# Attention and FP4 feed-forward block on eight cores: the last quantization pass on GpSimd, the rounding difference in bf16, and eight token units quantized during attention

**Trace summary.** One profiled execution on the slowest core, in us unless ns is written; L12 is line 12 of the kernel. 1 busy time (PEld: TensorE's weight loads), 2 busy tenths in 40 slices (PEclk: granted clock), 3 DMA queues, 4 the chain that ended last, 5 costly groups with the idle time before them and its releaser, 6 DMA issues.

```text
span 1344.8 us, 18840 instructions; the slowest of 8 cores (1339.0 to 1344.8 us)
## 1 busy us (share of the span) xinstructions
PE 1016.1 (76%) x6074; PEld 430.7 (32%) x6074; DVE 1062.3 (79%) x1252; ACT 699.1 (52%) x776; POOL 283.9 (21%) x279
## 2 busy tenths in 40 slices
PE   1256667688686767687776747999999999999993
PEld 0123222222222222222222213444444444444441
DVE  4765328988989898989989858999999977777771
ACT  1344459889797979799797922222222212221120
POOL 2354212233333333333333330000000000000000
PEclk9777979999898989999898969999999999999997
DMA  7644183343334434444434332232333222222211
GB/s 230 231 158 145 65 151 105 94 105 101 95 102 103 103 102 103 110 105 103 100 92 93 97 67 73 58 85 84 85 84 85 85 63 62 69 83 75 71 53 45
DMA packets 171552, 131.81 MB, mean 98 GB/s; under 512 B 144704, under 2 KB 145856, under 8 KB 171456
## 3 DMA queue, kind: packets, MB, share of 16 engines
q1 hardware_dynamic: 159088, 104.97, 29.9%
q0 software_dynamic: 12368, 25.63, 7.2%
HBM read 88.76 MB, written 12.71 MB: 75 GB/s over the span
## 4 chain that ended last, share of the span: by engine, by line
PE 34%; DVE 32%; issue 20%; ACT 8%; POOL 1%; DMA 1%; SPq 1%; DVEq 1%; ACTq 0%; POOLq 0%
DVE win L725 7%; DVE win L727 7%; PE psC L538 7%; PE psC L587 6%; DVE bm L704 6%; PE psS L567 6%; PE psS L570 6%; ACT P L674 6%; PE psS L509 3%; PE psS L453 3%; DVE rcp L710 3%; DVE scl L707 3%; DVE win L841 2%; PE psC L580 1%; DMA xr<-x_tok 1%
## 5 line engine op out<-in xcount | busy, mean ns | idle before, releaser
L674 ACT ACTIVATE P<-psS,negB 128x1024 bf16<-128x1024 f32 x512 | 517.7, 1160 | 67.0 <-PE psS L511 66.6
L538 PE MATMUL psC<-P,latN 128*64 128x512 bf16 x2048 | 281.9, 395 | 148.4 <-ACT P L674 86.2
L687 ACT ACTIVATE gs<-psS 128x512 f32<-128x512 f32 x96 | 53.8, 561 | 332.7 <-PE psS L570 292.8
L388 POOL TENSOR_TENSOR Mb<-win 128x1024 bf16<-128x1024 f32 (+1 forms) x72 | 133.5, 1854 | 411.2 <-DVE wqo L732 380.4
L538 PEld LDWEIGHTS psC<-P,latN 128*64 128x64 bf16 x2048 | 115.4, 111 | 315.2 <-issue 277.3
L567 PE MATMUL psS<-WgT,xqT 128*128 128x512 bf16 (+1 forms) x768 | 172.3, 368 | 44.4 <-DVE win L841 27.4
L570 PE MATMUL psS<-WuT,xqT 128*128 128x512 bf16 (+1 forms) x768 | 171.5, 367 | 0.0
L725 DVE SCALAR_TENSOR_TENSOR win<-Mb,win 128x1024 f32<-128x1024 bf16 (+1 forms) x132 | 155.3, 1177 | 18.6 <-ACT Mb L641 18.2
L727 DVE SCALAR_TENSOR_TENSOR win<-Mb,win 128x1024 f32<-128x1024 bf16 (+1 forms) x132 | 155.3, 1177 | 14.8 <-DVE win L725 1.4
L712 DVE SCALAR_TENSOR_TENSOR win<-win,rcp 128x1024 f32<-128x1024 f32 (+1 forms) x132 | 155.6, 1179 | 13.8
L509 PE MATMUL psS<-qT,latT 64*128 64x512 bf16 x512 | 155.3, 383 | 9.5 <-ACT P L674 8.9
(11 more groups left out here) (77 smaller groups left out, 725.2 us busy)
## 6 DMA issues: line engine op xcount, KB each, us to landing
xr<-x_tok SPq DMA_DIRECT2D x16, 1024.0 KB, 5.8
win<-Wg SPq DMA_DIRECT2D x22, 512.0 KB, 3.8
win<-Wu SPq DMA_DIRECT2D x22, 512.0 KB, 3.8
Wq_f<-Wq SPq DMA_DIRECT2D x4, 2048.0 KB, 15.7
win<-Wd SPq DMA_DIRECT2D x16, 512.0 KB, 3.9
xo<-x_tok POOLq DMA_DIRECT2D x16, 512.0 KB, 3.7
o_out<-xo POOLq DMA_DIRECT2D x16, 512.0 KB, 2.9
win<-x_tok SPq DMA_DIRECT2D x12, 512.0 KB, 4.2
```

The lines of the kernel that those rows point to most:

```text
L538: mm = e.matmul(psC[a * 64:(a + 1) * 64, n * 512:(n + 1) * 512], latN[:, w0:w0 + 64], P[(2 * g + a) % 4][:, c * 512:(c + 1) * 512], start= ...
L674: e.activation(out=P[(2 * g + a) % 4][:, :], in_=psS[ev % 3][:, :], func=AF.Exp, bias=negB[:, h:h + 1], scale=SCALE).then_inc(s_exp, 1)
```

**Timings so far.**

| what | value |
|---|---|
| median time | 1349.35 us (two runs, 1347.68 to 1351.02) |
| time of the profiled execution | 1346.34 us |
| its span on the slowest core | 1344.8 us |
| TensorE busy | 1016.1 us (76%) |
| VectorE busy | 1062.3 us (79%) |
| ScalarE busy | 699.1 us (52%) |
| GpSimd busy | 283.9 us (21%) |
| VectorE busy from 400 to 845 us | 383.92 of 445 us |
| ScalarE busy from 400 to 845 us | 344.74 of 445 us |
| TensorE busy from 1000 to 1345 us | 313.92 of 345 us |
| VectorE busy from 1000 to 1345 us | 261.24 of 345 us |
| exponentials (line 674) | 512, mean 1160 ns |
| issue of a transposing store (line 262) at 793.21 us | 1.20 us |

**Reference program.**

```python
def fp4_quant_dequant(x):
    xb = x.reshape(shape[:-1] + (shape[-1] // BLOCK, BLOCK))
    scale = jnp.max(jnp.abs(xb), axis=-1, keepdims=True) / 6.0
    scale = jnp.maximum(scale, jnp.float32(1e-12))
    xn = xb / scale
    idx = jnp.searchsorted(_MID, jnp.abs(xn))
    q = _GRID[idx] * jnp.sign(xn) * scale        # grid 0, .5, 1, 1.5, 2, 3, 4, 6
    return q.reshape(shape)

xn = _layernorm(x)
q = xn @ Wq.T;  kv = xn @ Wkv_down.T;  k = kv @ Wk_up.T;  v = kv @ Wv_up.T
attention = softmax(q k^T / 16) v @ Wo.T
h = silu(fp4_linear(xn, w_gate)) * fp4_linear(xn, w_up)      # 1024 -> 2816
x = x + attention + fp4_linear(h, w_down)                    # 2816 -> 1024
```

**Modification.** The multiplication by the scale moves from VectorE to GpSimd (`rescale`), in every stage. The second rounding pass writes its difference as bf16 into the buffer of the squares instead of as f32 into the input buffer, so the sign is moved into the division (`-SHRINK`). The scale is made by another instruction (a scalar_tensor_tensor with a broadcast constant instead of a tensor_scalar), and it has three buffers instead of two. Eight token units move from the feed-forward stage into attention, so that attention has 80 units instead of 72, and the first twelve of them are tokens. Their layer norm after the load moves from VectorE to GpSimd. In the feed-forward stage a unit is finished before the next begins, where before the rounding of one unit followed the division of the next; the first two loads of quantized tokens are issued earlier.

```diff
-X_ATT = [0, 1, 3, 4]
-X_FFN = [5, 7, 8, 9, 11, 12, 13, 15]
+X_ATT = [0, 1, 3, 4, 5, 7, 8, 9, 11, 12, 13, 15]
...
             def load(k):
-                e.wait_ge(s_qo, k - 2)
+                e.wait_ge(s_q, k - 2)
...
             def put(k):
...
-                e.wait_ge(s_qo, k + 1)
+                e.wait_ge(s_f, k + 1)
...
                 if k == UNIT_OF[("d", 0, 0)]:
                     e.wait_ge(s_sco, event(VO_AT[3]) + 1)
+                    load_xqT(0)
                 put(k)
                 if k + 3 < KF:
                     load(k + 3)
-            load_xqT(0)
...
+            def rescale(k):
+                F = UNITS[k][3]
+                NB = F // 16
+                dst, done, before = out_of(k)
+                e.wait_ge(s_q, k + 1)
+                if before:
+                    e.wait_ge(done, before)
+                e.tensor_tensor(out=dst[:, 0:F].rearrange("p (b w) -> p b w", w=16),
+                                in0=Mb[k % 2][:, 0:F].rearrange("p (b w) -> p b w", w=16),
+                                in1=scl[k % 3][:, 0:NB].unsqueeze(2).broadcast_to([128, NB, 16]),
+                                op=ALU.mult).then_inc(s_f, 1)
...
+            def load_normal(k):
+                t = UNITS[k][1]
+                e.wait_ge(d_win[k % 3], 16 * (loads_before(k) + 1))
+                e.tensor_scalar(out=win[k % 3][:, :], in0=win[k % 3][:, :], scalar1=rstd[:, t:t + 1],
+                                scalar2=nmr[:, t:t + 1], op0=ALU.mult, op1=ALU.add).then_inc(s_xn, 1)
+            load_normal(KA)
+            load_normal(KA + 1)
             for it in range(16):
                 for step, k in enumerate(att_units(it)):
...
                     square(k)
+                    if k > KA:
+                        rescale(k - 1)
+                    if UNITS[k + 2][0] == "x":
+                        load_normal(k + 2)
+            rescale(KF - 1)
...
-                v.tensor_scalar(out=sc, in0=bm[:, 0:NB], scalar1=6e-12, scalar2=1.0 / (6.0 * GRID),
-                                op0=ALU.max, op1=ALU.mult).then_inc(s_dv, 1)
+                v.scalar_tensor_tensor(out=scl[k % 3][:, 0:NB], in0=bm[:, 0:NB], scalar=6e-12,
+                                       in1=sixth[:, 0:1].broadcast_to([128, NB]), op0=ALU.max,
+                                       op1=ALU.mult).then_inc(s_dv, 1)
...
-                v.scalar_tensor_tensor(out=b, in0=M, scalar=KADD, in1=b, op0=ALU.add, op1=ALU.subtract).then_inc(s_dv, 1)
-                v.wait_ge(s_dv, dv.up())
-                v.scalar_tensor_tensor(out=dst[:, 0:F].rearrange("p (b w) -> p b w", w=16),
-                                       in0=b.rearrange("p (b w) -> p b w", w=16), scalar=-1.0,
-                                       in1=scl[k % 2][:, 0:NB].unsqueeze(2).broadcast_to([128, NB, 16]),
-                                       op0=ALU.mult, op1=ALU.mult).then_inc(s_qo, 1)
+                v.scalar_tensor_tensor(out=Mb[k % 2][:, 0:F], in0=Mb[k % 2][:, 0:F], scalar=KADD,
+                                       in1=win[k % 3][:, 0:F], op0=ALU.add, op1=ALU.subtract).then_inc(s_q, 1)
...
             for it in range(16):
                 for k in att_units(it):
...
-                    to_grid(k)
+                    block_max(k)
+                    inverted = block_inverse(k, block_scale(k))
                     if k > KA:
-                        from_grid(k - 1)
+                        round_off(k - 1, round_up(k - 1))
+                    to_unit(k, inverted)
...
             for k in range(KF, NU):
...
-                to_grid(k)
-                if k > KF:
-                    from_grid(k - 1)
-                if kind == "h" and g0 == 0 and t >= 2:
+                block_max(k)
+                to_unit(k, block_inverse(k, block_scale(k)))
+                if g0 == 0 and t >= 2:
                     add(t - 2)
+                round_off(k, round_up(k))
```

More of the change, by code:

```diff
@@ L49 @@
     UNITS += [("h", _t, c0, cl) for c0, cl in HGR]
-    if _t < len(X_FFN):
-        UNITS.append(("x", X_FFN[_t], 0, D))
 NU = len(UNITS)
@@ L169, in build_program @@
     eps = at("eps", [128, 1], F32, R5)
+    sixth = at("sixth", [128, 1], F32, R5 + 1472)
     negB = at("negB", [128, 8], F32, R5 + 32)
@@ L173, in build_program @@
     bm = at("bm", [128, 64], F32, R5 + 320)
-    scl = [at(f"scl{i}", [128, 64], F32, R5 + 576 + 256 * i) for i in range(2)]
+    scl = [at(f"scl{i}", [128, 64], F32, (R5 + 576, R5 + 832, R2 + 16384)[i]) for i in range(3)]
     rcp = at("rcp", [128, 64], F32, R5 + 1088)
@@ L201, in build_program @@
     s_sco, s_exp, s_av, s_ev, s_rec, s_ctx = [sem(n) for n in ("sco", "exp", "av", "ev", "rec", "ctx")]
-    s_dv, s_w, s_mp, s_ma, s_qo = [sem(n) for n in ("dv", "w", "mp", "ma", "qo")]
+    s_dv, s_w, s_mp, s_ma, s_q, s_f, s_xn = [sem(n) for n in ("dv", "w", "mp", "ma", "q", "f", "xn")]
     s_gu, s_sil, s_h, s_dn, s_out = [sem(n) for n in ("gu", "sil", "h", "dn", "out")]
@@ L314, in _ @@
                 put(k)
-                if k + 3 < NU and UNITS[k + 3][0] == "x":
-                    load(k + 3)
                 if kind == "h" and c0 == HGR[2][0] and t + 2 < 16:
@@ L326, in _ @@
             e.memset(selk[:], 0.5).then_inc(s_prep, 1)
+            e.memset(sixth[:], 1.0 / (6.0 * GRID)).then_inc(s_prep, 1)
             e.memset(latN[:].rearrange("p (k m) -> p k m", m=128)[:, :, 0:64], 1.0).then_inc(s_prep, 1)
@@ L337, in _ @@
                                     scalar2=nmr[:, t:t + 1], op0=ALU.mult, op1=ALU.add).then_inc(s_apply, 1)
+                if p >= 1 and 2 * (p - 1) in X_NOW:
+                    rescale(X_NOW.index(2 * (p - 1)))
                 if p == 1:
@@ L386, in square @@
                 e.wait_ge(s_w, k + 1)
-                e.wait_ge(s_qo, k)
+                e.wait_ge(s_f, k - 1)
                 e.tensor_tensor(out=Mb[k % 2][:, 0:cl], in0=win[k % 3][:, 0:cl], in1=win[k % 3][:, 0:cl],
                                 op=ALU.mult).then_inc(s_mp, 1)
+            def load_normal(k):
[5 more added lines that the diff above has]
+            load_normal(KA + 1)
             for it in range(16):
@@ L417, in _, with store @@
                 e.dma_start(out=xo[t][:, :], in_=x_tok[t * 128:(t + 1) * 128, :]).then_inc(d_xo[t], 16)
-            for t in range(16):
+            def store(t):
                 e.wait_ge(s_out, t + 1)
                 e.dma_start(out=o_out[t * 128:(t + 1) * 128, :], in_=xo[t % 2][:, :]).then_inc(d_st[t % 2], 16)
-                if t + 2 < 16:
-                    e.wait_ge(d_st[t % 2], 16 * (t // 2 + 1))
-                    e.dma_start(out=xo[t % 2][:, :], in_=x_tok[(t + 2) * 128:(t + 3) * 128, :]).then_inc(d_xo[t % 2], 16)
+            for k in (KF - 2, KF - 1):
+                e.wait_ge(out_of(k)[1], out_of(k)[2] + 16)
+            for k in range(KF, NU):
+                _, t, c0, _ = UNITS[k]
+                rescale(k)
+                if c0 == 0 and t >= 2:
+                    store(t - 2)
+                if c0 == HGR[1][0] and t >= 2:
+                    e.wait_ge(d_st[t % 2], 16 * (t // 2))
+                    e.dma_start(out=xo[t % 2][:, :], in_=x_tok[t * 128:(t + 1) * 128, :]).then_inc(d_xo[t % 2], 16)
+            store(14)
+            store(15)
             e.wait_ge(d_st[0], 128)
@@ L489, in chunk @@
                     norm(n0, None)
-            e.wait_ge(s_prep, 4)
+            e.wait_ge(s_prep, 5)
             e.wait_ge(s_con, 3)
@@ L639, in square @@
                 if k >= 2:
-                    e.wait_ge(s_qo, k - 1)
+                    e.wait_ge(s_f, k - 1)
                 e.activation(out=Mb[k % 2][:, 0:cl], in_=win[k % 3][:, 0:cl], func=AF.Square).then_inc(s_ma, 1)
@@ L679, in _ @@
             for k in range(KF, NU):
[L680 to L687, removed]
-                if k > KF:
-                    square(k - 1)
-            square(NU - 1)
+                _, t, c0, _ = UNITS[k]
+                for ci in (c0 // 512, c0 // 512 + 1):
+                    cg, cl = 6 * t + ci, HCH[ci][1]
+                    e.wait_ge(s_gu, cg + 1)
+                    if cg >= 2:
+                        e.wait_ge(s_h, cg - 1)
+                    e.activation(out=gs[cg % 2][:, 0:cl], in_=psS[cg % 3][:, 0:cl], func=AF.Silu).then_inc(s_sil, 1)
+                square(k)
         @blk.vector
@@ L695, in _, with blocks, block_max, block_scale @@
             dv = Count()
-            def to_grid(k):
+            def blocks(k):
                 F = UNITS[k][3]
[L701 to L704, removed]
+                return win[k % 3][:, 0:F].rearrange("p (b w) -> p b w", w=16)
+            def block_max(k):
+                v.tensor_reduce(out=bm[:, 0:UNITS[k][3] // 16], in_=blocks(k), axis=AX.X, op=ALU.max,
                                 apply_absolute_value=True).then_inc(s_dv, 1)
                 v.wait_ge(s_dv, dv.up())
-                v.tensor_scalar(out=sc, in0=bm[:, 0:NB], scalar1=6e-12, scalar2=1.0 / (6.0 * GRID),
```

(73 more changed lines are left out.)

**Outcome.** New time over old: 1.0228, so slower.

The changed kernel takes 1383.43 us (median of 11 runs) against 1351.31 us for the kernel before, measured beside it (median of 10): a ratio of 1.0228, 95% interval 1.0204 to 1.0252, so it is slower. Some executions of either kernel were disturbed; the ratio leaves them out. The profiled execution took 1377.96 us and its slowest core has a span of 1376.4 us, 31.6 us more than before.

What follows compares the result with a forecast made beforehand. Attention (VectorE's quantizing beside ScalarE's exponentials) and the feed-forward stage were taken to matter: 1349 - 57 + 40, with a few microseconds of GpSimd preparation, gave 1330 us, range 1285 to 1374.

Steps and rivals of the forecast that it cites:

- -57 us for the feed-forward stage with its entrance: Feed-forward stage: about 27 us saved on eight slow tokens and some 30 us at the entrance, 57 us taken off.
- +40 us for attention: Attention, now 80 units instead of 72, five in every head step: grows by about 40 us.
- The loop: Attention: store of k and load of k+3 wait for GpSimd's last pass; two units take 15.1 us, 7.6 us each.
- the term for VectorE, 6.0 us: Attention: VectorE's work on a unit falls from about 7.5 to 6.0 us; 6.0 enters the 15.1 us for two units.
- A wait of the scale shorter: VectorE's unit in attention: a wait of the scale saved beside one 1.23 us pass, from about 7.5 to 6.0 us.
- The price of the pass on GpSimd: GpSimd in attention: either pass, the square or the moved last pass, takes 1.9 us.
- the rival built on it: Attention: broadcast multiplication a microsecond above the square lengthens 80 units by 40 us and more, about 1378 us; slower 0.15.
- About 10 us: Token units in attention: GpSimd waits for the load itself, 4.7 + 1.2 + 1.9 + 2.0, about 10 us each, twelve times.
- some 30 us for the first three steps: Start of attention: the twelve token units add some 30 us to the first three steps.
- its step of five units: Attention: at 7.6 us per unit a step of five units takes 38 us against 37.
- Twenty-seven us: Feed-forward steps: all sixteen tokens at TensorE's 30.2 us instead of 33.6 for eight slow ones, about 27 us saved.
- The other 30 us: Feed-forward entrance: some 30 us saved, where the first two tokens took 87 us (798 to 885).

**Why the prediction was wrong.**

**The main cause.** The change made the kernel slower because in attention the multiplication by the scale went to GpSimd. With that pass alone put back on VectorE, and everything else changed, the kernel took 1344.4 us, 0.998 of the kernel before, against 1.0228 for the whole change. Attention then ended at 824.9 us, against 854.9 with the whole change and 788.6 before: 30 of the 66 us by which it had grown are the pass, and the other 36 us, with eight more units to quantize, are about what the entrance and the feed-forward stage gave back. On GpSimd the pass does two harms. It puts itself (1.92 us) and the square in front of it into the loop from a load through VectorE to the store and to the next load, which is queued behind that store. And VectorE's instructions with two inputs stand still where they meet its reads. Each of the two alone holds a unit of quantization at 7.5 to 7.8 us: with the loads issued ahead of the stores a unit fell from 8.3 to 7.5 us (0.986 of the time before), with a GpSimd pass of equal length that reads nothing it fell to 7.8 us (1.009), with both to 6.4 us (0.929).

**The range was missed: 1330 us forecast, 1383 us measured.** The forecast was -57 us for the feed-forward stage with its entrance and +40 us for attention, which added to 1349 makes 1332 even without the few microseconds of the preparation; nothing hangs on that rounding. In the profiles attention ended 66 us later, and the entrance and the feed-forward stage gave back 35 us. Against the forecast, attention's last thirteen steps lost 36 us and the entrance 22 us, and the first three steps cost 10 us less.

**The loop was right in kind and too short.** The prediction said that the load of unit k+3 waits behind the store of unit k for GpSimd's last pass, which stands behind the square of k+1, and that a pair of units would take 15.1 us, 7.6 us each. The chain of waits of the changed kernel shows exactly this ring, and with the load moved ahead of the store the kernel gained 3.7 points. But the ring took 16.5 us a pair (twice the median unit of 8.27 us). The step that failed is the term for VectorE, 6.0 us, which enters once a pair: it fits instructions that run while GpSimd reads nothing. From the start of the block maximum to the end of the division VectorE took 6.7 us on average, and 5.9 us with GpSimd's pass replaced by memsets. With GpSimd's two passes at work for 3.8 us in each unit, the scale took 0.90 us on average instead of 0.23, and the first rounding pass 1.52 us instead of 1.2. These two waits are 1.0 us. With the memsets they were gone and the pair took 15.5 us: 1.0 us less, and 0.4 us above the forecast, for which no run here names the term. And where the loop was cut, the waits alone held the unit at 7.5 us, so a correct loop of 15.1 us would have been no more than one of two limits.

**"A wait of the scale shorter" was the wrong sign.** The change replaces the tensor_scalar that makes the scale by a scalar_tensor_tensor with a broadcast constant, and the prediction counted its wait as saved. The new instruction takes 0.23 us where GpSimd is idle, and its mean in attention rose from 0.67 us in the kernel before to 0.90 us. The warning was there: in the kernel before, the old instruction took 0.20 us beside a GpSimd that only issued a DMA and 0.86 us with the square running, so a wait behind GpSimd was in it already.

**The price of the pass on GpSimd was right, and the rival built on it was not what happened.** The prediction's way to the slower side was a broadcast multiplication that takes a microsecond more than the square and ends at about 1378 us. It takes 1.92 us against 1.89. The time came out near that rival's figure for another reason: the microsecond was lost on VectorE.

**The tokens cost less than forecast at the start.** About 10 us were forecast for each of the twelve token units and some 30 us for the first three steps. Their divisions came 7.5 to 11.4 us apart, 9.5 us on average, and three steps ended 19.7 us later than before. The shortfall of attention lies in the other thirteen steps: 40.8 us each against 38 forecast and 37.2 before. The forecast set its step of five units against 37 us, but that is a mean: before, steps of five units (38.4 to 40.5 us) and of four (34.1 to 35.0 us) took turns.

**The feed-forward steps were right, its entrance was misread.** Twenty-seven us were forecast for the steps and 27.2 us came: from the first down projection to the last it took 437.6 us instead of 464.8, at 30.24 us a step. That the two agree so well is partly luck: the gaps that had been slow were seven and not eight and gave 23.3 us, and the last gap, which the forecast didn't count, gave the other 3.9 us (14.3 instead of 18.2). The other 30 us were read from a chain of waits whose entry at 885 us was taken for the end of the first two tokens' work. It was the second down projection; the first had begun at 851.0 us, and the chain hadn't passed through it (timeline of TensorE before):

```profile
851.02 1.89 PE L580 MATMUL psC<-Wvo,qT 128*128 128x512 bf16 x8
...
885.03 2.37 PE L580 MATMUL psC<-Wvo,qT 128*128 128x512 bf16 x8
```

The entrance thus took 53 us before, not 87, and 61 us after: TensorE waited 8.1 and 9.8 us for the hidden values there, and a rounding pass of VectorE took 3.84 us beside GpSimd in the second of these waits. Only the earlier load of quantized tokens (the first one; the second keeps its place in the code) gave something: TensorE's first gate product came 5.4 us ahead of the end of attention on VectorE, where it had come 9.7 us after it.

**What to carry to other kernels.**

When work goes from VectorE to GpSimd, sum VectorE's time again from rows in which GpSimd was busy, and count every instruction of VectorE with two inputs in SBUF as one that can wait for GpSimd's reads. One input is no guarantee: look for it in the trace. Look also at what the moved work releases: a store that waits longer holds up every load queued behind it, so issue the load first. Two limits of the same height hide each other; here the load ahead of the store gave 3.7 points, a GpSimd pass that reads nothing 1.3, and both together 9.4.

**What the hardware showed.**

VectorE's instructions with two inputs in SBUF that met a running tensor_tensor of GpSimd stood until it ended: the rounding pass took 2.31 us with GpSimd's pass beginning 0.7 us ahead of it and ended 1.1 us behind it; beside GpSimd's memsets it took 1.16 us. The block maximum, with one input, took its usual 1.22 us beside a square. The Trainium skill, page "SBUF — State Buffer", section "Who interferes with whom", says that a VectorE instruction with two SBUF inputs contends with a GpSimd instruction that reads SBUF, and not with one that only writes; the runs here agree, with 2.31 against 1.16 us.

Two inputs aren't the only case. The scale of the kernel before was a tensor_scalar with one input, and it ended only behind the square too:

```profile
462.71 1.88 POOL L388 TENSOR_TENSOR Mb<-win 128x1024 bf16<-128x1024 f32 x1 [6.07 <-DVE wqo L732]
...
463.79 0.86 DVE L707 TENSOR_SCALAR scl<-bm 128x64 f32<-128x64 f32 x1
```

And GpSimd can be the one that waits: in the changed kernel its multiplication by the inverses of attention's sums (128x512) took 1.16 us in attention and 2.05 us where a division of VectorE had begun 0.2 us ahead of it, ending 1.0 us behind the division.

Which of the two engines came first was not settled by order alone. With the load moved ahead of the store, the scale got in between GpSimd's square and its last pass (0.88 us); in the changed kernel three scales waited for both in a row while token units were quantized (2.97 to 3.45 us). And at the entrance to the feed-forward stage (timeline of the changed kernel) the rounding pass starts 0.8 us ahead of GpSimd's pass and still ends 1.1 us after it:

```profile
882.80 3.84 DVE L771 SCALAR_TENSOR_TENSOR win<-Mb,win 128x1024 f32<-128x1024 bf16 x1 [1.31 <-ACT Mb L679]
883.60 1.95 POOL L336 TENSOR_TENSOR wqo<-Mb,scl 128x1024 bf16<-128x1024 bf16 x1
```

GpSimd was issuing two DMAs when that rounding pass started; what held it in that 0.8 us no run here shows. It isn't a quirk of one profile: at the same place the pass took 3.84 us with the load moved ahead of the store and 3.83 us in two more of the runs (not with the memsets alone). Nor is the issuing of a DMA enough for it: elsewhere instructions of VectorE with two inputs of this size that began while GpSimd issued one, with no GpSimd arithmetic beside them, took 1.16 to 1.23 us.
